# Softmax sums of two attentions shared out on the channel rows, with the output product straight from them

## The diff under test

The softmax sums no longer go through tokens as rows. A product with a fixed 0/1 matrix (`sums`, `head_sum`) spreads each head's sum over the 32 rows of its head, and `share` takes the reciprocal of that and multiplies `ctx_u` by it in place, in pieces of 512, 256 and 256 columns (`A_PIECES`, `B_PIECES`). The output weights are laid out with the same gaps between heads (`heads_apart`), so that four products accumulate the projection in PSUM straight from `ctx_u`, on top of the residual, which a product with the identity puts there. Mean, variance and the normalisation are taken from PSUM. In stage B VectorE copies the contexts in place of ScalarE, adding 1e-30 in the rows of sums. The rounding of the last sublayer's weights goes from VectorE to GpSimd, its second half and `taps_F` behind the cross-attention. `keep_clock` has 3 products in place of 10 at the end of stage A. The second load of `w_attn` grows from 128 KB to 640 KB, and that of `w_xattn` shrinks by 63.5 KB.

```diff
-        WARM = (10, 4)
+        WARM = (3, 4)
+        A_PIECES = [(0, slice(0, G * P)), (1, slice(0, G * P // 2)), (1, slice(G * P // 2, G * P))]
+        B_PIECES = [(0, slice(0, 2 * S)), (1, slice(0, S)), (1, slice(S, 2 * S))]
...
+            def sums(n, t, cols, ps=None):
+
+                pe.wait_ge(ctx_u_ready, n + 1)
+                if n == 0:
+                    pe.wait_ge(ld_wo, 16)
+                if ps is None:
+                    ps = for_dve(shared_ready, n + 1)
+                mm(ps[:, cols], head_sum, ctx_u[:, 0, t, cols], start=True, stop=True).then_inc(dve_full, 1)
...
-                if m in (0, 2):
-                    acc[0] = for_acc(ctx_u_ready, t + 1)
+                if m in (0, 2, 4):
+                    acc[0] = for_acc(ctx_u_ready, m // 2 + 1)
...
+            def project_A(ps, t, groups):
+                for g in groups:
+                    last = mm(ps[:, t * D:(t + 1) * D], ctx_u[:, 0, t, g * P:(g + 1) * P], a_wo[:, g * P:(g + 1) * P],
+                              start=False, stop=(g == G - 1))
+                return last
+
+            def residual(ps, t):
+                mm(ps, ident, xb[:, t, :], start=True, stop=False)
...
                     if g % 2 == 0:
-                        acc[0] = for_acc(ctx_u_ready, 2 * (B + b) + g // 2 + 1)
+                        acc[0] = for_acc(ctx_u_ready, 4 + g // 2)
+                    if g == G - 1:
+                        acc[0] = for_dve(ctx_u_ready, 6)
                     pe.wait_ge(probsT_ready, PAIRS + HPG * (m + 1))
                 for i in range(HPG):
                     h = HPG * g + i
                     last = mm(acc[0][ROWS * i:ROWS * i + HD + 1, (g % 2) * S:(g % 2 + 1) * S], vB[:, b, kt, h, :],
                               probsT_B[(H * b + h) % NPB][:, kt * S:(kt + 1) * S], start=(kt == 0),
                               stop=(kt == KT - 1))
-                    if kt == KT - 1:
+                    if kt == KT - 1 and g < G - 1:
                         last.then_inc(probsT_used, 1)
-
+                if kt == KT - 1 and g == G - 1:
                     last.then_inc(dve_full, 1)
+
+            def project_B(ps, t, g):
+                q0 = (g % 2) * S + t * P
+                return mm(ps[:, 0:D], ctx_u[:, 0, g // 2, q0:q0 + P], b_wo[:, g * P:(g + 1) * P], start=False,
+                          stop=(g == G - 1))
...
                 if s == NPAIR + 2:
+                    sums(3, *B_PIECES[0])
                     for kt in range(KT):
                         context_B(B * G - 1, kt)
-                if s == HP - 1:
+                if s == HP - 2:
 
                     pe.wait_ge(wabs_ready, 1)
                     ps = for_dve()
                     mm(ps[:, 0:2], ones, wabs[:, :], start=True, stop=True).then_inc(dve_full, 1)
                 if s == HP + 3:
-                    tokens_B(0)
-                    keep_clock(banks[3], 3)
-                    context_T(B)
+                    sums(4, *B_PIECES[1])
+                    sums(5, *B_PIECES[2])
+                    pe.wait_ge(xb_ready, 3)
+                    pe.wait_ge(shared_ready, 5)
+                    tokens = [for_dve(xs_ready, 2) for _ in range(TPB)]
+                    for t, ps in enumerate(tokens):
+                        residual(ps[:, 0:D], t)
+                        for g in range(G - 1):
+                            project_B(ps, t, g)
                     keep_clock(banks[3], 1)
-                    project_out(B, b_wo, ctx_nT[:, B % 2, :])
+                    pe.wait_ge(shared_ready, 6)
+                    for t, ps in enumerate(tokens):
+                        project_B(ps, t, G - 1).then_inc(dve_full, 1)
                     keep_clock(banks[3], 12)
                     layer_T(1, 0)
...
+                if m == PPB + 1:
+                    sums(1, *A_PIECES[1])
                 if 3 <= m < PAIRS + 3:
                     context_A(m - 3)
-                if (b := turn(m, PPB + 3, PPB)) is not None:
-                    tokens_A(b)
+                if m == PPB:
+                    sums(0, *A_PIECES[0])
+                if m == PPB + 3:
+                    sums2 = for_dve(shared_ready, 3)
+                    tokens = for_dve(xs_ready, 1)
+                    pe.wait_ge(xb_ready, 1)
+                    pe.wait_ge(shared_ready, 2)
+                    residual(tokens[:, 0:D], 0)
+                    project_A(tokens, 0, range(G))
+                    sums(2, *A_PIECES[2], sums2)
+                    residual(tokens[:, D:2 * D], 1)
+                    project_A(tokens, 1, range(G // 2))
+                    pe.wait_ge(shared_ready, 3)
+                    project_A(tokens, 1, range(G // 2, G)).then_inc(dve_full, 1)
                     keys_E()
-                if (b := turn(m, PPB + 4, PPB)) is not None:
-                    context_T(b)
-                if (b := turn(m, PPB + 5, PPB)) is not None:
-                    project_out(b, a_wo, ctx_nT[:, b % 2, :])
                     values_E()
                     keep_clock(banks[3], WARM[0])
...
+            def keep_context(acc, t, cols, used, guard=None):
+
+                if used is not None:
+                    dve.wait_ge(probsT_used, used)
+                if guard is None:
+                    ins = v.tensor_copy(ctx_u[:, 0, t, cols], acc[:, cols])
+                else:
+                    ins = v.tensor_scalar(ctx_u[:, 0, t, cols], acc[:, cols], guard, None, ALU.add)
+                ins.then_inc(ctx_u_ready, 1)
+
+            def share(n, t, cols):
+
+                ps = from_pe()
+                inv = (junk[:, :], inv_row[:, 0:S], inv_row[:, S:2 * S])[n % 3]
+                link(v.reciprocal(inv, ps[:, cols]))
+                v.tensor_tensor(ctx_u[:, 0, t, cols], ctx_u[:, 0, t, cols], inv, ALU.mult).then_inc(shared_ready, 1)
...
+                v.reciprocal(wscale[:, :], wmean[:, :]).then_inc(wscale_ready, 1)
...
-                if s == HP + 1:
-                    ternary_weights()
                 if 0 <= s + Q_AHEAD - 1 < NPAIR:
                     rest_B(s + Q_AHEAD - 1)
                 if 0 <= s < NPAIR:
                     max_B(s)
                 if 1 <= s < NPAIR + 1:
                     maxima_B(s - 1)
+                if s == HP - 2:
+                    weight_means()
                 if s == HP - 1:
-                    weight_means()
-                if (b := turn(s, HP + 4, HP)) is not None:
-                    norm_B(b)
-                if (b := turn(s, HP + 6, HP)) is not None:
-                    add_residual(1, b)
+                    keep_context(banks[3], *B_PIECES[0], PAIRS + 2 * HPG, guard=b_guard)
+                if s == HP + 2:
+                    keep_context(banks[3], *B_PIECES[1], PAIRS + 3 * HPG, guard=b_guard)
+                    share(3, *B_PIECES[0])
+                    keep_context(from_pe(), *B_PIECES[2], None, guard=b_guard)
+                    share(4, *B_PIECES[1])
+                    share(5, *B_PIECES[2])
+                    norm_layer(1, 0, [from_pe()[:, 0:D] for t in range(TPB)])
...
-                if (b := turn(m, 5, PPB)) is not None:
-                    keep_context(b, 0, PPB * b + 2)
-                if m == PPB + 2:
+                if m == 5:
+                    keep_context(banks[3], *A_PIECES[0], 2)
+                if m == PPB:
                     dve.wait_ge(ld_x, 16)
                     dve.wait_ge(ld_wo, 16)
                     v.tensor_tensor(xb[:, :, :], x0[:, :, :], a_bo.rearrange("p (o d) -> p o d", o=1)
                                     .to_broadcast([P, NT, D]), ALU.add).then_inc(xb_ready, 1)
-                if (b := turn(m, PPB + 3, PPB)) is not None:
+                if m == PPB + 1:
                     cut_rings(RINGS_A2)
-                    keep_context(b, 1, PPB * (b + 1))
-                    norm_A(b)
-                if (b := turn(m, PPB + 5, PPB)) is not None:
-                    add_residual(0, b)
+                    keep_context(banks[0], *A_PIECES[1], 4)
+                    share(0, *A_PIECES[0])
+                    share(1, *A_PIECES[1])
+                if m == PPB + 3:
+                    keep_context(banks[3], *A_PIECES[2], 6)
+                    share(2, *A_PIECES[2])
+                    tokens = from_pe()
+                    norm_layer(0, 0, [tokens[:, t * D:(t + 1) * D] for t in range(TPB)])
                     values_E()
...
+            def ternary(n, w, dst):
+                if n == 0:
+                    pool.wait_ge(wscale_ready, 1)
+                tmp = vB_tmp[:, :, :].rearrange("p t d -> p (t d)")
+                link(g_.tensor_scalar(tmp, w, wscale[:, n:n + 1], MAGIC, ALU.mult, ALU.add))
+                link(g_.tensor_scalar(tmp, tmp, MAGIC, 1.0, ALU.subtract, ALU.min))
+                link(g_.tensor_scalar(dst[:, :], tmp, -1.0, None, ALU.max))
...
-                if s == HP + 2:
-                    taps_F()
+                if s == HP:
+                    ternary(0, f_w1, w1q)
...
+            ternary(1, f_w2, w2q)
```

(98 more changed lines are left out.)

## The program it belongs to

```python
def _L0_attn_ref(x, Wq, Wk, Wv, Wo, bo, rel_emb):
    ...
    attn = jax.nn.softmax(scores / np.sqrt(hd), axis=-1)
    ctx = jnp.einsum('bhqk,bhkd->bhqd', attn, v)
    ctx = ctx.transpose(0, 2, 1, 3).reshape(b, s, h * hd)
    return ctx @ Wo + bo

def _L0_xattn_ref(q, k, v, mask, Wq, bq, Wk, bk, Wv, bv, Wo, bo):
    ...
    attn = jax.nn.softmax(attn, axis=-1)
    attn = jnp.where(all_invalid.reshape(Bsz, 1, 1, 1), 0.0, attn)
    out = jnp.einsum('bhqk,bhkd->bhqd', attn, vh)
    out = out.transpose(0, 2, 1, 3).reshape(Bsz, Sq, E)
    return out @ Wo.T + bo
```

## The kernel as it stood

| | before |
|---|---|
| time, median of 3 (lowest to highest) | 164.74 us (164.14 to 172.0) |
| profiled execution, its own time | 165.41 us |
| its span, slowest core | 163.6 us |
| spans of the 8 cores | 157.2 to 163.6 us |
| granted TensorE clock by core | 0.934 to 0.990 |
| PE busy | 143.4 us, 88% |
| VectorE (DVE) busy | 89.3 us, 55% |
| ScalarE (ACT) busy | 59.4 us, 36% |
| GpSimd (POOL) busy | 38.2 us, 23% |
| chain that ended last | PE 52%, ACT 14%, issue 13%, DVE 12%, DMA 5%, POOL 2% |

### One profiled run, no edit

How to read it: one execution, slowest core, us unless ns; L and a number is a source line. 1 busy time by engine, 2 the same in 40 slices (tenths; PEclk the granted TensorE clock), 3 DMA queues, 4 the chain that set the end, 5 groups by cost and what they waited for, 6 DMA issues and landing times.

```text
span 163.6 us, 2713 instructions; the slowest of 8 cores (157.2 to 163.6 us)
## 1 busy us (share of the span) xinstructions
PE 143.4 (88%) x987; PEld 79.1 (48%) x987; DVE 89.3 (55%) x250; ACT 59.4 (36%) x117; POOL 38.2 (23%) x90
## 2 busy tenths in 40 slices
PE   7989699779779899998688999889999999899970
PEld 2746376445334443343333566549775632443730
DVE  1469659236899998846247532446863053062252
ACT  3109959820555996585100132010102003300120
POOL 0034175901045455223511001014310010010001
PEclk9999999999999999999999999999888888866887
DMA  4899431196000000000005999000000000000000
GB/s 126 224 296 312 148 100 64 50 216 220 2 0 2 4 0 0 4 0 0 0 4 168 320 315 304 30 0 0 4 0 0 0 0 0 0 4 0 0 0 16
DMA packets 3616, 12.00 MB, mean 73 GB/s; under 512 B 546, under 2 KB 2227, under 8 KB 3188
## 3 DMA queue, kind: packets, MB, share of 16 engines
q1 hardware_dynamic: 3172, 10.82, 21.2%
q10 hardware_dynamic: 432, 1.02, 2.5%
HBM read 10.98 MB, written 0.85 MB: 72 GB/s over the span
## 4 chain that ended last, share of the span: by engine, by line
PE 52%; ACT 14%; issue 13%; DVE 12%; DMA 5%; POOL 2%; SPq 1%; POOLq 0%; DVEq 0%; ACTq 0%
PE bank L701 5%; ACT sp_buf L1142 5%; DMA mask_col<-in_mask_t 5%; PE bank L930 4%; PE bank L947 3%; PE act_ring L515 3%; PE bank L515 3%; PE act_ring L958 3%; PE act_ring L686 3%; PE bank L668 3%; ACT pt_buf L1092 3%; PE act_ring L722 2%; DVE maxB L1443 2%; PE bank L982 2%; PE bank L1011 2%
## 5 line engine op out<-in xcount | busy, mean ns | idle before, releaser
L515 PE MATMUL act_ring<-identb 128*128 128x512 bf16 x78 | 23.8, 435 | 0.0
L1443 DVE TENSOR_REDUCE maxB<-bank 128x1 f32<-128x512 f32 x32 | 19.9, 683 | 1.9 <-PE bank L668 1.4
L1785 POOL TENSOR_TENSOR rstd<-var_eps,minus_half 128x2 f32<-128x2 f32 x6 | 4.2, 696 | 54.3 <-DVE var_eps L1696 37.9
L1142 ACT ACTIVATE sp_buf<-sp_buf,neg_max 128x128 f32<-128x128 f32 (+1 forms) x32 | 11.8, 444 | 7.0 <-DVE neg_max L1422 6.9
L515 PEld LDWEIGHTS act_ring<-identb 128*128 128x128 bf16 x78 | 8.1, 108 | 10.7 <-issue 8.2
L515 PE MATMUL bank<-identb 128*128 128x512 bf16 x42 | 10.5, 379 | 0.0
L668 PE MATMUL bank<-kh_buf,qv_buf 64*128 64x512 bf16 x32 | 8.9, 384 | 1.7 <-DVE maxB L1443 1.1
L1422 DVE TENSOR_REDUCE neg_max<-sp_buf 128x2 f32<-128x512 f32 (+1 forms) x12 | 8.1, 677 | 3.0 <-POOL sp_buf L1792 3.0
L686 PE MATMUL act_ring<-qB,kh_buf 64*128 64x256 bf16 x64 | 9.6, 270 | 0.0
L1792 POOL TENSOR_SCALAR_AFFINE_SELECT sp_buf<-sp_buf 128x256 f32<-128x256 f32 (+1 forms) x12 | 5.7, 485 | 15.6 <-DVE sp_buf L1414 15.6
L556 PE MATMUL bank<-zero_tile 128*128 128x512 bf16 x26 | 8.0, 448 | 1.2 <-DVE zero_tile L1377 1.2
(11 more groups left out here) (273 smaller groups left out, 255.3 us busy)
## 6 DMA issues: line engine op xcount, KB each, us to landing
big<-in_light_consts SPq DMA_DIRECT2D x1, 2596.5 KB, 11.7
early<-in_w_light SPq DMA_DIRECT2D x1, 1920.0 KB, 18.4
wf<-in_w_ffn SPq DMA_DIRECT2D x1, 1024.0 KB, 7.2
wr<-in_w_routed SPq DMA_DIRECT2D x1, 899.0 KB, 13.8
early<-in_w_xattn SPq DMA_DIRECT2D x1, 841.5 KB, 9.2
kh_buf<-k_dram SPq DMA_DIRECT2D x4, 192.0 KB
cst<-in_consts ACTq DMA_DIRECT2D x1, 544.0 KB, 6.6
wf<-in_w_ffn SPq DMA_DIRECT2D x1, 512.0 KB, 11.6
```

Source lines behind the costliest of these rows:

```text
L515: mm(bank[:, 0:512].rearrange("p (k n) -> p k n", n=P), identb[:, :], identb[:, :].rearrange("p (o n) -> p o n", o=1).to_broadcast([P, 512 ...
L1142: last = nc.scalar.activation(probs[:, n % 4, k * keys:(k + 1) * keys], scores[:, n % NSC, k * keys:(k + 1) * keys], ACT.Exp, bias=neg_max ...
L1443: v.tensor_reduce(maxB[:, b, t, 2 * pair + i:2 * pair + i + 1], ps[:, :], AX.X, ALU.max)\
```

## A guess before measuring

Both rewritten tails were taken as bound by latency, each engine waiting for the one before. To 164.7 us came 3.3 in stage A and 2.4 in stage B, together 5.7: 170.4 us, range 166.0 to 174.5.

## Measured

The edit cost 7.7% of the run time.

The changed kernel took 177.75 us (median of 4 runs, 176.79 to 179.03) against 165.15 for the kernel before on the same chip. The ratio is 1.077, with a 95% interval of 1.072 to 1.083: slower by 12.6 us, where 5.7 were forecast. Of the four executions of the kernel before, one took 172.0 us in a slower state and is left out of the ratio; the median of the other three is 164.74, against which the loss is 13.0 us.

The account below looks back on a forecast made before the run.

Parts of the forecast that it names:

- The main cause: Both stage tails: reciprocals of 512, 256 and 256 columns in series on VectorE; stage A plus 3.3 us, stage B plus 2.4.
- the lower clock: TensorE behind its new waits in both tails: a lower clock could add more; no time was given.
- The price of a wide reciprocal: VectorE in both tails: about 6.2 ns a column, so 1.7 us for 256 columns and 3.3 for 512.
- The products behind the shares: Stage A tail, TensorE: the queued products after the first two pieces take 1.3 us.
- The spreading product in front of stage B's last contexts: Stage B tail: this product puts the last contexts back by 0.5 us.
- The last products of each stage: End of both tails, just ahead of the moments: 0.5 us in stage A, 0.6 in stage B.
- The other side: Wide reciprocals stream near one column per cycle, both tails shorten, 161.2 us; faster by over 2% had chance 0.08.
- a credit that was not there: Both tails lose two rounds of transposes, a copy and the residual addition: about 1.9 us each at one column per cycle.
- Off the path: GpSimd's new work lies off the path; no time was added for it.

## Afterwards

### Why the prediction missed: the direction and its main cause were right, the size was not

Forecast were 170.4 us, with 166.0 to 174.5 as the range; measured were 177.75 against 165.15.

**The main cause.** Before, VectorE took reciprocals of 16 columns of softmax sums; the change takes them of 512, 256 and 256 columns in each of two attentions, in series. They take 3.36 and 1.75 us where a plain copy of the same shape takes 0.69 and 0.42, which is 10.7 us more for all six. With all six replaced by plain copies the kernel took 160.63 us, 1.0015 (0.9990 to 1.0041) times the kernel before, while the changed kernel took 1.077 to 1.084 times it. Everything that was lost hangs on them: about 8.6 us by their own length, and 4.5 by the lower clock of TensorE behind the waits that they make.

**The price of a wide reciprocal, right.** The prediction took the slope from two small pairs: two reciprocals of 8 columns in 0.27 us, two of 16 in 0.37, so 6.2 ns a column, 3.3 us for 512 and 1.7 for 256. Measured were 3.36 and 1.75, 6.3 ns a column between them. The Trainium skill, in "VectorE: DVE Perf Modes" (Walkthrough: the 8-slice pipeline in each mode), says that this engine divides iteratively, with a repeat count of 8 for the reciprocal. That it costs several times a plain operation agrees with the trace. An estimate from that page's 0.96 GHz and 8 repeats would be 8.3 ns a column; the measured 6.3 decides.

**The step that failed: the lower clock was named and given no time.** The prediction said that TensorE stands idle in the new waits and that a lower clock behind them "could add more", and its sum held zero for it. It cost 4.5 us: with products that nobody reads put into the waits, the kernel took 168.94 us and not 173.47 on the same chip. Before, no wait at these places was longer than 0.8 us for TensorE and the granted clock was 1.00. After, TensorE waited 3.79 us in stage A and the clock granted behind that was 0.50, 1.2 GHz. In stage B it waited 2.10 us, worked 0.70 us still at 1.00, waited 1.51 us, and behind that the clock was 0.50. The products behind stage A's second share (a share is the reciprocal of one piece and the multiplication by it) then took 3.3 us where they take 1.8 at the full clock, and those at the end of stage B 5.0 where they take 2.7. The Trainium skill, "TensorE: Matmul & The Clock Gate" (Part 1: The HAM clock gate), has idleness bring the clock to 1.2 GHz and activity to 2.4 GHz; with that the trace agrees.

**The products behind the shares, too short.** For the projection of the first tokens and the spreading product of the last piece 1.3 us were allowed; at the full clock they take 1.8. The spreading product in front of stage B's last contexts was put at 0.5 and moved them by 0.84 (82.61 against 76.23, less the 5.54 by which the normalised tokens of stage A were later). The last products of each stage, put at 0.5 and 0.6, take 0.8 and 0.9 with the clock held. Together these slips are about 2 us: with the clock held, stage A took 4.2 us more from its first copy of contexts to its moments, the mean and variance for the normalisation, than before (13.7 against 9.5), where 3.3 were forecast, and stage B 3.4 more, where 2.4 were. So of the 12.6 us, 5.7 were forecast, 1.9 are these slips and 4.0 is what the clock adds inside the two stages. The rest, about 1 us, is not placed: the slowest core, which sets the time, lies further behind the others (2.1 us over the median core's span on the last chip, 0.6 before), and what puts it there is open.

**The other side, and a credit that was not there.** The prediction held that if a wide reciprocal went at one column per cycle, each tail would shorten by 1.9 us and the kernel take 161.2, 3.5 under 164.7 (two tails of 1.9 make 3.8, so the two figures do not quite fit). The run with plain copies is that case, and it gained nothing measurable. Stage A is 0.9 us shorter from its first copy of contexts to its moments (8.6 against 9.5), stage B's moments come the same 45.9 us behind. The median core's span fell by 0.4 us (157.35 against 157.75), but the slowest core's, which sets the time, rose by 0.35 (158.75 against 158.4). A low clock at another place is a part of that: in the profiled execution core 7 took 47.3 us between the moments of the two stages, and its granted clock was 0.50 from 44 to 47 us, at the start of stage B. With plain copies in stage A alone two cores showed the same (53.1 and 52.9 us where the others took 50.7 to 51.5); in the kernel before all eight took 45.9. The change has 3 filling products in place of 10 just ahead of that; whether that is the reason, no run tests. The transposes, the copy and the residual addition do leave, but a spreading product of 1.1 us in front of the last contexts and 2.7 us of products behind the last share but one come in their place. Stage B ends on TensorE there, not on VectorE.

**Off the path, as forecast.** The prediction put GpSimd's new work off the path. GpSimd took over the rounding of weights and its busy time grew from 38.2 to 46.6 us, and the second load of weights grew by 512 KB. With both in place, and only the six reciprocals replaced by plain copies, the kernel took 1.0015 times the kernel before, so neither costs anything that can be measured.

### What to carry to other kernels

Spreading a divisor over the rows of its data multiplies the reciprocals: at 128 rows their price went by columns, 6.3 ns each, and that 32 rows held the same number saved nothing. Look for a slope between two small sizes of an operation before it is made wide, and take the reciprocal while the sums are still narrow, as the kernel before did with 0.37 us for two of 16 columns. When an engine gets a new wait of several microseconds on another one, put a time on what the waiting engine does next at its lower clock; in this kernel that was a third of the loss (4.5 of 13.4 us). A filler, a product whose result nobody reads, works only ahead of the instruction that waits, and asking for a buffer can be such an instruction: with 16 fillers behind it they ran 5.3 us on the path, with the same 16 ahead of it the kernel gained 4.5 us.

### What the runs showed of the hardware that was not expected

- Reciprocals of f32 on VectorE: 3.358 us for 128x512 and 1.750 for 128x256, within 10 ns in all six, from PSUM to SBUF. That is 6.3 ns a column and 0.14 us to start.
- In stage B two shorter waits of TensorE, 2.10 and 1.51 us with 0.70 us of products between them, were followed by a granted clock of 0.50 just as one wait of 3.79 us in stage A was. The products between the two waits still had 1.00.
- The kernel before took 165.2 us on one chip and 160.0 to 160.2 on two others; the loss by the change was 12.6 us on the first and 13.4 on the last. On the first chip the granted clock was 0.81 from 115 us on in the slowest core (core 4), and the part behind the moments of stage B took it 80.0 us, against 74.3 on core 2 with 1.00 up to 145 us.
